# Two similarity layers on one core: both kernel matrices staged side by side, stores and steps in another order

## The edit

The second kernel matrix gets a half of `turned` of its own, and DVE no longer waits for the first one's write before it turns the second. On SP, the two stores of the previous pair move ahead of the loads of a coming pair's blocks, the second norms are loaded back between the stores, and the write of the first kernel matrix moves ahead of the wait for the stores and the load of `s`. ACT writes v1's high part ahead of the second `normalise` and l2's ahead of the second pair of exponentials. DVE takes the remainders of v0 to v3 later among the steps of the first graph.

```diff
# swap_kernel (SP)
-                                 turned[of, 0:NC * C].rearrange("s (r x) -> s r x", r=P // BLOCK)).then_inc(k_out, 16)
+                                 turned[of, NC * C * b:NC * C * (b + 1)].rearrange(
+                                     "s (r x) -> s r x", r=P // BLOCK)).then_inc(k_out, 16)
# step (SP)
                 norms_out(u, 1)
+                if previous is not None:
+                    store(u - 1, previous, 0)
+                norms_back(u, 1)
+                if previous is not None:
+                    store(u - 1, previous, 1)
                 if following is not None:
 
                     sp.wait_ge(xT_ready, ND * u + 2 * ND)
                     operands.load_blocks(sp, following)
-                norms_back(u, 1)
+                swap_kernel(u, 0)
                 if previous is not None:
-                    for b in range(B):
-                        store(u - 1, previous, b)
                     sp.wait_ge(y_stored, START + 16 * B * u)
                 sp.dma_start(s[:], pair_rows(pair)).then_inc(xres_loaded, 16)
-                swap_kernel(u, 0)
# turn (ACT)
                 highs("v0")
                 exps(0)
+                highs("v1")
                 if before:
                     normalise(u - 1, 1)
-                highs("v1", "v2", "v3")
+                highs("v2", "v3")
...
-                highs("l0")
+                highs("l0", "l2")
                 exps(1)
-                highs("l2", "l1", "l3", "o0", "o1", "o2", "o3", "g0", "g2", "g1", "g3")
+                highs("l1", "l3", "o0", "o1", "o2", "o3", "g0", "g2", "g1", "g3")
# kernel_transposed (DVE)
-                    if b > 0:
-                        dve.wait_ge(k_out, BLOCK_LOADS * (B * u + b))
-                    else:
+                    if b == 0:
                         dve.wait_ge(half_out, BLOCK_LOADS * (B * u + B))
-                    at = turned[:, 0:NC * C].rearrange("p (r m c t) -> p c m r t", r=P // BLOCK, c=NC, m=NC, t=BLOCK)
+                    at = turned[:, NC * C * b:NC * C * (b + 1)].rearrange("p (r m c t) -> p c m r t", r=P // BLOCK, c=NC, m=NC, t=BLOCK)
# turn (DVE)
+                whole_gram(0)
                 lows("v0")
-                whole_gram(0)
-                lows("v1")
                 scaled_adjacency(0)
                 cosines(0)
-                lows("v2")
+                lows("v1")
                 gaussians(0)
                 normalisers(0)
-                lows("v3")
+                lows("v2")
                 combine(0)
                 kernel_transposed(0)
+                lows("v3")
```

## What the kernel has to compute

```python
z_l = jnp.einsum('bnd,ed->bne', h, W_lang)
z_g = jnp.einsum('bnd,ed->bne', h, W_grav)
v = jnp.einsum('bnd,ed->bne', h, W_V)
zn = z_l / jnp.maximum(jnp.linalg.norm(z_l, axis=-1, keepdims=True), EPS)
A_l = jnp.maximum(jnp.einsum('bnd,bmd->bnm', zn, zn), 0.0) * not_eye
d2 = jnp.maximum(sq + jnp.swapaxes(sq, -1, -2) - 2.0 * jnp.einsum('bnd,bmd->bnm', z_g, z_g), 0.0)
A_g = jnp.exp(-d2 / (2.0 * sigma * sigma)) * not_eye
K_l = _row_stochastic_causal(A_l, causal_mask)     # times adj, then over its row sum
K_g = _row_stochastic_causal(A_g, causal_mask)
K = w_l * K_l + (1.0 - w_l) * K_g
out = jnp.einsum('bnm,bmd->bnd', K, v)
return jnp.einsum('bnd,ed->bne', out, W_O)
# around it: x = _layernorm(x + layer(x))
```

## Where the time went without the edit

| | before |
|---|---|
| median of 3 runs | 2028.36 us (2018.42 to 2030.8) |
| profiled execution, its own time | 2031.01 us |
| its span in the trace | 2029.2 us |
| PE, busy | 1848.5 us, 91% |
| DVE, busy | 1529.5 us, 75% |
| ACT, busy | 916.4 us, 45% |
| GpSimd (POOL), busy | 712.7 us, 35% |
| DMA packets | 440761, of which 288363 under 512 B |

### Its profile

How to read it: one execution, slowest core, us unless ns; L and a number is a source line. 1 busy time by engine, 2 the same in 40 slices (tenths; PEclk the granted TensorE clock), 3 DMA queues, 4 the chain that set the end, 5 groups by cost and what they waited for, 6 DMA issues and landing times.

```text
span 2029.2 us, 32123 instructions
## 1 busy us (share of the span) xinstructions
PE 1848.5 (91%) x9048; PEld 1526.7 (75%) x9048; DVE 1529.5 (75%) x4568; ACT 916.4 (45%) x1914; POOL 712.7 (35%) x685
## 2 busy tenths in 40 slices
PE   6999999999899999989998999998999999998895
PEld 6999999995677777777777777776777777776773
DVE  6888888885577777777777776587877777777676
ACT  4787787774233433433333343343433333333332
POOL 5788888882122232222222221222322222222221
PEclk9999999999999999999999999999999999999997
DMA  2332333362455565555556556356555555656534
GB/s 85 105 114 104 123 114 104 123 211 70 120 140 135 129 141 148 146 134 139 150 146 155 134 131 167 85 153 152 134 139 131 149 145 139 154 146 152 134 115 129
DMA packets 440761, 269.98 MB, mean 133 GB/s; under 512 B 288363, under 2 KB 362859, under 8 KB 440716
## 3 DMA queue, kind: packets, MB, share of 16 engines
q1 hardware_dynamic: 440716, 269.43, 49.6%
HBM read 168.63 MB, written 100.73 MB: 133 GB/s over the span
## 4 chain that ended last, share of the span: by engine, by line
SPq 22%; DMA 22%; PE 17%; DVE 8%; issue 5%; ACT 1%; DVEq 0%; ACTq 0%; POOL 0%; POOLq 0%
SPq L93 12%; DMA half_blocks<-l_turned 9%; PE wide L1577 8%; DMA out_x<-l_s 7%; DMA kernel_blocks<-l_turned 6%; DVE l_turned L1350 4%; SPq L971 4%; PE l_ring L1540 3%; PE l_ring L1544 3%; SPq L985 2%; SPq L991 2%; PE l_ring L1523 1%; DVE l_uT L1216 1%; PE l_ring L1498 1%; SPq L998 1%
## 5 line engine op out<-in xcount | busy, mean ns | idle before, releaser
L1062 POOL TENSOR_TENSOR l_kT<-l_kT 128x512 fp32r<-128x512 f32 x64 | 82.4, 1288 | 974.3 <-ACT l_kT L1135 974.3
L1498 PE MATMUL l_ring<-l_wvo,l_xT 128*128 128x512 f32 x1536 | 353.9, 389 | 1.0 <-DVE l_s L1289 1.0
L1498 PEld LDWEIGHTS l_ring<-l_wvo,l_xT 128*128 128x128 f32 x1536 | 288.1, 188 | 61.7 <-DVE l_s L1289 1.9
L1099 ACT ACTIVATE l_uT<-l_ring 128x512 fp32r<-128x512 f32 x256 | 145.0, 593 | 364.7 <-PE l_ring L1544 364.6
L1540 PE MATMUL l_ring<-l_xT,l_wg 128*128 128x512 f32 x640 | 188.0, 426 | 121.5 <-DVE l_uT L1216 121.3
L1540 PEld LDWEIGHTS l_ring<-l_xT,l_wg 128*128 128x128 f32 x640 | 118.3, 196 | 180.2 <-DVE l_uT L1216 159.1
L1577 PE MATMUL wide<-l_uT,l_xT 128*128 128x512 f32 x1024 | 249.5, 403 | 0.0
L1577 PEld LDWEIGHTS wide<-l_uT,l_xT 128*128 128x128 f32 x1024 | 203.0, 198 | 45.7
L1216 DVE TENSOR_TENSOR l_uT<-l_ring,l_uT 128x512 fp32r<-128x512 f32 x256 | 166.2, 676 | 75.4 <-ACT l_uT L1099 71.7
L1141 ACT ACTIVATE l_s<-l_s,l_nmr,l_rstd 128x512 f32<-128x512 f32 x128 | 96.9, 805 | 223.8 <-POOL l_nmr L1057 223.8
L1498 PE MATMUL l_ring<-l_v,l_kT 128*128 128x512 f32 x768 | 181.4, 392 | 17.6 <-issue 17.0
(11 more groups left out here) (146 smaller groups left out, 3298.3 us busy)
## 6 DMA issues: line engine op xcount, KB each, us to landing
l_x_tr<-out_x SPq DMA_DIRECT2D x128, 256.0 KB, 6.8
half_blocks<-l_turned SPq DMA_DIRECT2D x256, 128.0 KB, 2.7
l_halfT<-half_blocks SPq DMA_DIRECT2D x64, 512.0 KB, 4.7
l_s<-out_x SPq DMA_DIRECT2D x32, 1024.0 KB, 5.2
out_x<-l_s SPq DMA_DIRECT2D x64, 512.0 KB, 4.3
a_x_in<-in_x SPq DMA_DIRECT2D x32, 512.0 KB, 3.2
a_x_res<-in_x SPq DMA_DIRECT2D x32, 512.0 KB, 4.0
out_x<-a_yout SPq DMA_DIRECT2D x32, 512.0 KB, 2.8
```

The lines of the kernel that those rows point to most:

```text
L1062: nc.gpsimd.tensor_tensor(lo, kT[:, b].rearrange("p q x t -> p x q t"), hi.bitcast(F32), ALU.subtract).then_inc(kT_ready, 1)
L1099: nc.scalar.activation(target(name, par)[HI], ring[:, order.bank(name)], ACT.Copy).then_inc(hi_ready, 1)
L1498: ins = nc.tensor.matmul(ring[:, bank], lhs(l, k), rhs(r, k), start=(n == 0), stop=(n == 3 * len(ks) - 1))
```

## Expected

PE was taken as the bound, losing 3.8 us a step (121.5 us in all) to ring banks DVE frees late; 3.8 x 0.72 = 2.7 us a step over 31 steps saves 85 us, giving 1943 us, range 1910 to 1990.

## On the chip

New time over old: 0.9116, so faster.

The kernel after took 1850.36 us (median of 4 runs, 1847.8 to 1855.1), against 2029.58 us of the kernel before in the same session: a ratio of 0.9116 with a 95% interval of 0.9055 to 0.9177. Chips differ by some per cent here (the kernel before took 2055.5 and 2076.8 us beside the two sets of experiments), so kernels are compared by their ratio to the kernel before on the same chip.

A forecast was written before the change was run, and what follows sets the result against it.

The forecast's parts named there:

- one wait for DVE: On PE before the g projections: waiting for a ring bank DVE has not freed, 3.8 us a step, 121.5 us over 32 steps.
- the prediction's costs: On SP: 8.0 us of block loads moved behind the second store, and s loaded after the first kernel write; transfers get tighter.
- This is the ceiling of the gain: PE's wait before the g projections, 121.5 us over all 32 steps, taken as the most the change could gain.
- I leave about a quarter of the ceiling for new waits: Allowance for tighter transfers, v2 and v3 freed later and uneven steps: 3.8 x 0.72 = 2.7 us a step, 85 us gained.
- for two reasons: DVE frees banks late, standing 2.9 us a step for v1's high part and 2.9 us for the first kernel matrix's write.
- comes at about the same time as before: On SP: the first kernel write's timing hardly changes, as 8.0 us of block loads now stand behind the second store.
- a tightening for s: On SP: s is loaded after the first kernel write and ahead of the second matrix, so these transfers get tighter; unsized separately.
- SP's list becomes the bound: Rival: PE stands 5 us a step for a late second matrix, 155 us lost, 2062 us; slower by over 1%: chance 0.06.

## Afterwards

### Why the prediction was right in its direction and wrong in its size

The prediction was that the change makes the kernel faster, 1943 us in a range of 1910 to 1990. It took 1850.36 us, ratio 0.9116 (0.9055 to 0.9177), outside the range.

**The main cause of the outcome is the order of the transfers that SP issues.** With that order alone, and everything else as before, the kernel took 0.9169 (0.913 to 0.9208) of the time before, that is 0.0831 of the whole gain of 0.0884. Before, SP stood 134.6 us in all for stores that it had issued just ahead, while the first kernel matrix lay ready (its write went out 5.9 us after it was turned, at the median) and DVE, and behind it PE, waited. Now the block loads stand between the stores and the wait for them, which no longer shows, and the matrix's write goes out ahead of that wait and of the 1 MB load of s. With SP's order alone the write went out 3.1 us after the matrix was turned, and PE's wait before the g projections fell from 121.3 to 19.4 us. What each move within that order is worth was not run. The page "DMA: Bandwidth & Descriptors" of the Trainium skill has this among its "Rules for kernel authors": issue a transfer early, compute, and wait on its semaphore late. The trace agrees, with other transfers in the place of the computing: 134.6 us of wait for the stores before, and none within the steps after.

**What was right.** That PE is the bound and loses its time in one wait for DVE, before the g projections, and that the change removes this wait: it went from 121.5 to 0.1 us. The separate half of the staging tile, which the prediction counted on, is worth something by itself (0.9467), so the direction wasn't luck alone; but SP's new order, which brings nearly the whole gain, stood among the prediction's costs.

**The first step that failed: "This is the ceiling of the gain", 121.5 us.** That sum holds only the time in which PE stood still. The stall cost more after it ended: behind a stop of 3.00 us the granted clock was 0.50, that is 1.2 GHz, and the gram matmuls ran at half speed. The mean granted clock was 0.973 over 2029.2 us before and 0.992 over 1853.3 us after; the clock lost 54.8 us of full speed then (0.027 x 2029.2) and 14.8 now, which is 40 us less. That is an upper estimate of what came back of the 54.6 us by which PE's busy time fell, as part of the low clock fell while PE stood; counted only where PE had a matmul at work, the low stretches in the traces cost 42.3 us and 7.1, so 35 came back. A part of the rest is the restart: four matmuls behind a stop of 3.12 us took 1.20 us at full clock, for 1.07 in an unbroken row. The page "TensorE: Matmul & The Clock Gate" of the Trainium skill ("Terms") prices a spell of throttled clock at its length times the share of the pulses withheld, so, as an estimate, at half of it at 1.2 GHz. The trace agrees roughly: four matmuls took 1.91 us at a granted clock of 0.50 against 1.07 us at full clock, so 0.84 of the 1.91 us were lost. The kernel before with PE's stop filled by ten matmuls a step, whose results are overwritten, bears it out: the granted clock was 0.987 (0.961 to 0.971 without them on that chip) and the ratio 0.9851 (0.9805 to 0.9896), with DVE's wait for the write no shorter (88.1 us for 83.8). The rows for it were in the trace before: the g matmuls had a mean of 426 ns on the page and the value matmuls, of the same shape, 389.

**The second: "I leave about a quarter of the ceiling for new waits".** 121.3 us of PE's idle time went, not 85. The new waits came only to 7.1 us, for the kernel matrices on PE (0.7 before). The two misses add up: 121.3 + 54.6 = 175.9 us of span.

**The third: DVE is late "for two reasons", half of it at v1.** The 2.9 us a step that DVE stood for ACT's high part of v1, a value item, were slack for the most part. With SP's order alone they stayed in full (90.4 us) and PE's wait all but went; with the new order of steps alone they went and nothing was gained (0.9971, 0.9932 to 1.001), since DVE waited instead for norms and writes that SP sends when it sends them. The prediction counted two waits of one engine as if the engine would be earlier by their sum; but DVE's later waits end with transfers, and these were not earlier.

**The fourth: the first kernel write "comes at about the same time as before".** At the median of some 30 steps it is through 12.8 us after the step's first l projection begins, for 17.8 before. The prediction saw that s is loaded after the write, and took it as a tightening for s; it is also a transfer of 1 MB taken out of the write's way: at the median the write was through 4.1 us after its issue, for 5.5. That load now lies ahead of the second matrix's write, which was through 6.3 us after its issue, for 3.1; PE's waits for kernel matrices came to no more than the 7.1 us all the same.

**The other way the prediction weighed, that SP's list becomes the bound and PE waits for the second matrix,** is a real mechanism, but not this kernel's. With the separate half of the tile and only the norms moved ahead of the block loads, SP waited for the norms (146.4 us) and for the stores (111.0 us), PE waited 50.6 us for kernel matrices, and the ratio was 0.9651 (0.9612 to 0.9689) against 0.9467 (0.9419 to 0.9515) for the separate half alone. In the kernel after the wait for the norms is as long (147.2 us), but the one for the stores is gone.

**The separate half of the staging tile** gives 0.9467 (0.9419 to 0.9515) alone. In the kernel after, DVE turns the first matrix so early that it again lies 6.0 us at the median before its write goes out behind the block loads; with a half of its own for the second matrix nothing waits for that. Beside the other two parts it keeps DVE from waiting 80.6 us for the write, and PE from 39.1 us; without it the ratio was 0.9189 (0.9148 to 0.9231). That this is slower than the whole change is likely by the waits, but the intervals overlap, and the two were not timed on one chip.

### What to carry to other kernels

A wait in an in-order list of transfers held up everything behind it here, so look at what the issuer waits for before you shorten the work of the engine that waits for the issuer, and put long transfers that nobody is waiting for between a store and the wait for it. Two waits on one engine don't add up to a gain when the later one ends with a transfer that comes at its own time. The price of a stop of PE is its idle time and what the clock takes afterwards: compare the mean of one matmul behind the stop with that of the same shape elsewhere.

### What the runs showed of the hardware

- Of 27 stops of PE of 2.9 to 3.5 us in the two layers of the kernel before, 19 were followed by a stretch at a granted clock of 0.50; behind others of the same length, as one of 3.12 us, it stayed at 1.00. Filling the stops with matmuls was worth 28 us of 2055.
- In the kernel after, a write of norms, 1 KB, was waited for 5.9 us at most and 4.6 us in the mean (147.2 over 32). It landed 4.9 us after its issue at the median, a 64 KB write of a kernel matrix 3.0 us after: so bytes alone aren't the reason, and what is wasn't tried.
- The first kernel matrix's write was through 5.5 us after its issue behind a load of 1 MB and 4.1 us after it ahead of that load (medians of 32 steps, before and after); the second one's 3.1 us after its issue with that load well ahead of it, before, and 6.3 us right behind it, after.
